# Row maxima, reciprocals and one set of expert weights, held for VectorE in PSUM instead of SBUF

**Profiler page.** How to read it: one execution, slowest core, us unless ns; L and a number is a source line. 1 busy time by engine, 2 the same in 40 slices (tenths; PEclk the granted TensorE clock), 3 DMA queues, 4 the chain that set the end, 5 groups by cost and what they waited for, 6 DMA issues and landing times.

```text
span 2875.6 us, 57664 instructions
## 1 busy us (share of the span) xinstructions
PE 1765.7 (61%) x22454; PEld 1359.4 (47%) x22454; DVE 1709.1 (59%) x4672; ACT 1211.2 (42%) x2729; POOL 1968.6 (68%) x2052
## 2 busy tenths in 40 slices
PE   7887867878736885568736885568736873002102
PEld 6656754656525654456535654456525652002001
DVE  1236855875666765666666865765666765573322
ACT  4433644555424553455424653445424551222110
POOL 0003777777777777777777777777777777777775
PEclk9998988989768987789668987789768986555556
DMA  2101231232222222232222222232222212222121
GB/s 104 66 34 55 85 119 51 87 118 87 52 87 86 85 85 55 87 118 87 53 86 86 85 85 55 86 118 86 53 86 86 85 51 55 52 52 52 51 51 36
DMA packets 75612, 215.51 MB, mean 75 GB/s; under 512 B 36425, under 2 KB 37834, under 8 KB 71344
## 3 DMA queue, kind: packets, MB, share of 16 engines
q0 software_dynamic: 65536, 134.35, 18.1%
q1 hardware_dynamic: 7728, 78.59, 7.3%
q10 hardware_dynamic: 2176, 0.52, 0.1%
HBM read 212.80 MB, written 0.52 MB: 74 GB/s over the span
## 4 chain that ended last, share of the span: by engine, by line
POOL 65%; issue 21%; PE 7%; DVE 4%; ACT 1%; DMA 1%; POOLq 0%; SPq 0%; DVEq 0%
POOL ring L1427 65%; PE ps L371 6%; PE ps L374 1%; DMA ring<-in_table,idx 1%; DVE modes L1004 1%; DVE kv L985 1%; ACT ring L829 0%; DVE ring L983 0%; DVE oneh L1219 0%; DVE oneh L1203 0%; DVE oneh L1221 0%; DVE sims L1224 0%; DVE sims L1206 0%; DVE oneh L1201 0%; SPq L349 0%
## 5 line engine op out<-in xcount | busy, mean ns | idle before, releaser
L1427 POOL DMA_INDIRECT ring<-in_table,idx x2048 | 1968.4, 961 | 882.5 <-issue 622.9
L985 DVE TENSOR_REDUCE kv<-ring 128x128 f32<-128x2048 f32 x128 | 464.4, 3636 | 281.0 <-ACT ring L829 277.6
L829 ACT ACTIVATE ring<-ring,wts 128x128 f32<-128x128 f32 x1264 | 376.3, 394 | 563.8 <-DMA ring<-in_table,idx 559.2
L371 PE MATMUL ps<-w_now,mixed 128*48 128x128 f32 x768 | 143.0, 370 | 211.5 <-ACT mixed L736 211.5
L371 PE MATMUL ps<-modes,fw_now 128*32 128x16 f32 x9216 | 125.6, 190 | 208.8 <-DVE modes L1004 187.0
L371 PEld LDWEIGHTS ps<-cst,pixT 128*128 128x128 f32 x2048 | 244.1, 200 | 12.4 <-issue 11.5
L1004 DVE TENSOR_TENSOR modes<-modes,ps 64x576 f32<-64x576 f32 x128 | 148.3, 1159 | 169.8 <-PE ps L371 167.7
L371 PE MATMUL ps<-cst,pixT 128*128 128x96 f32 x2048 | 244.8, 283 | 0.2
L371 PE MATMUL ps<-zxT,cst 128*128 128x512 f32 x512 | 228.3, 599 | 22.0 <-ACT zxT L736 22.0
L371 PEld LDWEIGHTS ps<-w_now,mixed 128*48 128x48 f32 x768 | 127.5, 174 | 220.2 <-ACT mixed L736 214.9
L371 PEld LDWEIGHTS ps<-modes,fw_now 128*32 128x32 f32 x9216 | 108.0, 115 | 252.1 <-DVE modes L1004 218.6
(11 more groups left out here) (184 smaller groups left out, 2848.6 us busy)
## 6 DMA issues: line engine op xcount, KB each, us to landing
fw_now<-in_fw SPq DMA_DIRECT2D x32, 2304.0 KB, 9.7
ring<-in_table,idx POOLq DMA_INDIRECT x2048
cst<-in_const SPq DMA_DIRECT2D x1, 568.5 KB, 3.8
img_in<-in_x SPq DMA_DIRECT2D x8, 64.0 KB
pk_s<-in_pk SPq DMA_DIRECT2D x1, 512.0 KB
out_h<-res ACTq DMA_DIRECT2D x8, 64.0 KB, 2.5
wq_s<-in_wq SPq DMA_DIRECT2D x2, 130.0 KB
w_all<-in_w1s SPq DMA_DIRECT2D x1, 256.0 KB
```

The lines of the kernel that those rows point to most:

```text
L371: return nc.tensor.matmul(out_, lhsT, rhs, start=start, stop=stop, **kw)
L829: ins = nc.scalar.activation(rows, rows, ACT.Copy, scale=wts[:, k * K + m:k * K + m + 1])
L985: v.tensor_reduce(kv[:, k * P:(k + 1) * P], strided(ring, slot * K * P, [(1, P), (P, K)]), AX.X, ALU.add).then_inc(slots, 1)
L1427: pool.indirect_dma_start(out=ring[:, o:o + P], out_offset=None, in_=table, in_offset=bass.IndirectOffsetOnAxis(ap=idx[:, k * K + m:k * K ...
```

**Timings so far.**

| | before |
|---|---|
| median of three runs | 2880.48 us |
| the profiled execution: its time, and the span in the trace | 2877.43 us, 2875.6 us |
| GpSimd busy | 1968.6 us (68%) |
| TensorE, VectorE, ScalarE busy | 1765.7, 1709.1, 1211.2 us |
| share of the chain that ended last: GpSimd, issue, TensorE, VectorE | 65%, 21%, 7%, 4% |
| GpSimd waiting for its first row numbers | 258.6 us, once |
| GpSimd waiting for a place in the ring | 0.9 us, three times |
| granted TensorE clock, mean | 0.79 of full speed |

**Computes.**

```python
# first attention
scores = jnp.where(j >= i, -jnp.inf, scores)
scores = jnp.where(i == 0, 0.0, scores)
att = jax.nn.softmax(scores, axis=-1)
att = jnp.where(i == 0, 0.0, att)
...
# product-key memory: 16 table rows for each token and head, weighted and summed
k = jnp.einsum('bnhk,bnhkd->bnhd', kv_scores, keys_table[ind])
v = jnp.einsum('bnhk,bnhkd->bnhd', kv_scores, values_table[ind])
# second attention, over k and v
sim = jnp.where(causal, sim, neg)
attn = jax.nn.softmax(sim, axis=-1)
```

**Patch.** Row maxima and reciprocals are written to PSUM: those of the first attention into bank 6, where its scores stood, those of the second into bank 1. The row sums stay in SBUF. The weights of piece 6 are copied to PSUM bank 5, where the first attention's values stood before ScalarE took them, so VectorE now waits for that (`v1`) ahead of piece 6. The tail's two softmaxes, and the pieces after the loop, are as before.

```diff
-        red = sb("red", 96)
+        red = sb("red", 32)
...
+        ROWS, V_BANK = ((BANKS[0]["scores"] - 1) * BANK, 3 * HE * K + 3 * K), (BANKS[0]["v"][1] - 1) * BANK
...
-            def weights_near(ks, seq):
-
-                seq.add(v.tensor_copy(dve_words(WEIGHTS, [(1, len(ks) * K)]), wts[:, ks[0] * K:(ks[-1] + 1) * K]))
-                seq.so_far(dve)
-                return {k: dve_words(WEIGHTS + i * K, [(1, K), (0, P)]) for i, k in enumerate(ks)}
+            def weights_near(ks, seq, at):
+
+                seq.add(v.tensor_copy(dve_words(at, [(1, len(ks) * K)]), wts[:, ks[0] * K:(ks[-1] + 1) * K]))
+                seq.so_far(dve)
+                return {k: dve_words(at + i * K, [(1, K), (0, P)]) for i, k in enumerate(ks)}
...
-                seq.add(v.tensor_reduce(red[:, 48 * i:48 * i + 16], rows, AX.X, ALU.max))
-                seq.so_far(dve)
-                v.tensor_tensor(rows, rows, strided(red, 48 * i, [(1, 16), (0, S)]), ALU.subtract).then_inc(att[i]["dve"], 1)
+                seq.add(v.tensor_reduce(dve_words(ROWS[i], [(1, 16)]), rows, AX.X, ALU.max))
+                seq.so_far(dve)
+                v.tensor_tensor(rows, rows, dve_words(ROWS[i], [(1, 16), (0, S)]), ALU.subtract).then_inc(att[i]["dve"], 1)
...
-                total, inverse = red[:, 48 * i + 16:48 * i + 32], red[:, 48 * i + 32:48 * i + 48]
+                total, inverse = red[:, 16 * i:16 * i + 16], dve_words(ROWS[i] + 16, [(1, 16)])
...
-                v.tensor_tensor(rows, rows, strided(red, 48 * i + 32, [(1, 16), (0, S)]), ALU.mult).then_inc(att[i]["dve"], 1)
+                v.tensor_tensor(rows, rows, dve_words(ROWS[i] + 16, [(1, 16), (0, S)]), ALU.mult).then_inc(att[i]["dve"], 1)
...
-                wseq = Steps(weights_seq, 3, 0 if g_last is None else g_last + 1)
+                wseq = Steps(weights_seq, 4, 0 if g_last is None else g_last + 1)
...
-                def pieces(turn, ks, near=()):
+                def pieces(turn, ks, near=(), at=WEIGHTS):
                     if turn is not None:
-                        weights = weights_near(near, wseq) if near else {}
+                        weights = weights_near(near, wseq, at) if near else {}
...
-                pieces(g_rank, later[1])
+                if g_rank is not None:
+                    reached(dve, att[0]["act"], ATT_ACT[0], "v1", g)
+                pieces(g_rank, later[1], later[1], V_BANK)
```

**Forecast.** GpSimd's gathers were taken to set the pace. Piece 6 (13.3 us) and the softmaxes (13.2) made 26.5, counted as 24 since 8 to 9 of the 35 us excess stay: 2856.5 us, range 2850 to 2865.

**Outcome.** New time over old: 0.9914, so faster.

The changed kernel took 2856.52 us (median of six runs, 2853.16 to 2858.4) against 2881.09 us for the kernel before in the same sessions: 24.6 us less, ratio 0.9914, 95% interval 0.9901 to 0.9927. It is faster by more than 0.2%.

What follows compares the result with a forecast made beforehand.

Steps and rivals of the forecast that it cites:

- What bounds the kernel: From first row numbers to near the end, GpSimd sets the pace: 2048 gathers averaging 0.961 us, 622.9 us of issue.
- The memory of the operand, not the speed of the operation: Beside piece 6: multiply still 2.29 us with weights in PSUM, but its gather takes 0.94 us instead of 2.84.
- The sum: Piece 6 (13.3 us) and softmaxes (13.2 us), seven groups each, together 26.5 us; counted as 24, all on the gather chain.
- its last step: From 26.5 us to 24, because 8 to 9 of the 35 us gather excess belong to pieces after the loop.
- The seven multiplies: Piece 6 in the seven groups that have it under gathers: 1.90 us each, 13.3 us.
- The softmaxes: Four softmax operations of one group: 0.79, 0.70, 0.15 and 0.25 us, so 1.9 a group, 13.2 over seven.
- the 35 us: Excess hidden in the mean of all gathers, 2048 x 0.017 us, on which the change acts.
- 8 to 9: Part of the 35 us, in us, at pieces after the loop, multiplied from SBUF as before, so not gained.
- The added wait: Before piece 6, for ScalarE's second value copy: piece 6 and masked scores 3 to 4 us later, absorbed by VectorE's 13.8 idle.
- The strongest way to a slower kernel: Later softmax delays Fourier work and ranking; GpSimd waits for ring places, 4 us in each of seven groups, ending near 2885.

**Why the prediction was right in time, and which of its steps were rough.**

**The cause.** The kernel got faster by 24.6 us (2881.1 to 2856.5) because 35 operations of VectorE (28 subtractions and multiplications of 128x1024 in the two softmaxes, seven multiplies of 128x2048) no longer read two operands from SBUF while GpSimd gathers. Such an operation holds a gather: an undisturbed one takes 0.944 us, with the next issued 0.30 us behind it, and one issued during such a multiply took up to 3.1 us in the kernel before. GpSimd's chain of 2048 gathers is the time of the kernel from its first row numbers on. Before, the gathers were busy 1968.4 us, of which 35.1 lay above 0.944 us each (the holds); after, 1942.3 with 9.0. In eight kernels that differ in what VectorE reads from where, in copies and in a wait, with holds from 9.0 to 55.8 us, the median time less the holds lies between 2844.1 and 2847.5 us. The time follows the holds almost one for one, wherever in the loop they lie.

**What bounds the kernel: right.** The prediction had GpSimd's gathers set the pace, so that every microsecond of a hold is one of the kernel. GpSimd never waited for a place in the ring in the changed kernel, and with the weights of 33 further multiplies back in SBUF the kernel lost 45 us, with 45.1 us of holds at them.

**The memory of the operand, not the speed of the operation: right.** The prediction had the multiply take as long from PSUM, and the gather beside it shrink to 0.94 us. The multiply takes 2.27 us from SBUF and 2.29 from PSUM. A gather issued in it took 2.84 and 0.94. With every step, copy and wait of the change kept and only the words in SBUF, the kernel took 2869.6 us, 13 more than the change. The 94 gathers issued during operations with one operand in PSUM took 0.94 or 0.95 us each in the changed kernel. The Trainium skill, page SBUF — State Buffer, section "Who interferes with whom", states that a VectorE instruction with two SBUF inputs contends with a GpSimd instruction that reads SBUF; the gathers here take their row numbers from SBUF, and the trace agrees, with 0.94 against 2.84 us. It also says there that a VectorE instruction with at most one SBUF input, outside its two-port modes, doesn't contend: the reductions over 1024 elements from SBUF, with gathers of 0.94 or 0.95 us beside them, agree too.

**The sum: near in total (24 forecast, 24.6 measured), rough in its terms, and its last step luck.** The seven multiplies were taken at 1.90 us each, 13.3 in all, and had cost 13.9 (the first of them is not piece 6 but piece 8 of the first group, at 2.25). The softmaxes were taken at 1.9 us a group from one group, 13.2 in all, and had cost 11.0: the same subtraction held a gather by 0.04 us in one group and by 0.79 in another. So the two terms were 24.9 and not 26.5. The prediction then went from 26.5 to 24 by way of the 35 us that all gathers take above their usual length, less 8 to 9 for the multiplies that stay in SBUF. But 35 less 8 to 9 is 26 to 27: no term of the prediction stands behind the last 2.5 us, and that they landed at 24 is luck. The 8 to 9 was good (8.8 before and 8.5 after, one of the eight multiplies in the loop and not behind it), and all holds together fell by 26.1 us.

**The step that was missing: a hold has no fixed price.** The prediction treated 1.90 us as what a multiply costs. It is what a multiply costs at one place of GpSimd's rhythm, in which a gather starts every 1.25 us. A gather issued during the operation ends 0.81 us after it, so the price is the operation's end plus 0.81, less what the gather would have ended at. With the moved words in SBUF but in the order of the change, with its copy and its wait, the multiply began 0.03 to 0.06 us behind a gather's start in five of seven groups and cost 0.96 us; the kernel was 10 us faster than before (2869.6 us) with no further operand out of SBUF. Three short copies ahead of it put it 0.66 us later behind the weight copy (0.97 against 0.31 us), so that it began 0.44 to 1.15 us behind a gather's start, and brought the seven holds from 8.9 to 11.8 us (the time was 2872.6, with runs that overlap those without the copies). With the wait alone and no copy it began 0.14 to 0.27 us ahead of a gather in five groups, the seven holds were 12.8 us, the time 2873.9. The sums of the two last were forecast from the rule, as 12 and 13 us; in each, two of the seven groups cost otherwise than forecast. So about 10 us were to be had by order alone, which the prediction did not see; from there PSUM gave 13 more by the medians. (These two and the 24.6 us differ by 1.7, as the kernel before took 2881.1 us beside the change and 2879.4 beside the experiments. By the holds the shares are 9.8 and 16.3 of 26.1 us.) The gain from the order does not come on top of the gain from PSUM: where nothing is held, the place in the rhythm is worth nothing.

The halves did not add up either. Piece 6 alone in PSUM gave 11.8 us, the softmax words alone 8.4, together 20.2 against 22.8 by the same runs of the kernel before; in holds 13.6 and 9.7, together 23.3 against 26.1. Part of it is seen: with the softmax words alone the seven multiplies met the rhythm at worse places and cost 15.2 us instead of 13.9.

**The added wait: right.** The prediction let piece 6 and the softmax behind it come 3 to 4 us later and called that absorbed. VectorE stood 3.3 us on average ahead of the weight copy, 23.1 us over seven groups. Nothing of it shows in the time. In one group it idled 13.5 us for a transfer some 60 us later, as before (13.8). The strongest way to a slower kernel, that the later softmax would stop GpSimd at the ring, did not come.

**What to carry to other kernels.**

Where GpSimd's gathers set the pace, the gathers' durations are the first thing to read: almost every one above the usual length names the VectorE operation that ends 0.8 us before it does. Move one of that operation's operands, best the small one, to PSUM, even at the price of a copy and a wait, as long as VectorE has idle time before its results are needed; here 1.9 to 2.25 us of gather time came back for each operation of 2.3 us, and nothing to 0.9 us for one of 1.2 us.

Price such a move by all holds summed over the whole trace, not by one instance times the count, and expect untouched operations to change their price too. A control with the same order but the old memory is what separates the move from the shift in phase; here the shift alone was worth 10 us.

**What the runs showed of the hardware that I had not expected.**

A gather that is already under way when the two-operand operation begins was usually not held: in the kernel with the moved words in SBUF, one begun 0.05 us ahead of the multiply took 0.94 us, and one begun 0.07 us behind it 3.03 us. But the border isn't sharp. With only the softmax words in PSUM, one gather began 1.06 us ahead of the recorded start of the multiply, while VectorE was still at the two copies in front of it, and was held all the same, until 0.82 us past the multiply's end:

```profile
742.98 1.27 DVE L1054 COPY pix<-ps 64x512 f32<-64x512 f32 x2
743.12 4.15 POOL L1428 DMA_INDIRECT ring<-in_table,idx  x1 [0.30 <-issue]
744.18 2.27 DVE L984 TENSOR_TENSOR ring<-ring,wts 128x2048 f32<-128x2048 f32 x1
```

That gather lost 3.21 us, more than the multiply lasts; in another group of that kernel one that began 0.37 us ahead of the multiply lost 2.53. Three more were held though they began 0.07 to 0.09 us ahead, one of them in the kernel before (3.19 us, beside piece 8 of the first group). All five multiplies stand right behind copies from PSUM. It looks as if a queued operation can claim its second read before it is recorded as running; no run isolates this, and it stays open.

The Trainium skill, page SBUF — State Buffer, section "SBUF: two separate sides", states that whichever instruction starts first gets the port pair that VectorE and GpSimd share for its whole length. On VectorE's side most of the trace agrees: a gather issued 0.05 us or more into the multiply ended 0.81 or 0.82 us after the multiply's end. By recorded starts the five above do not. On the gather's side the trace differs: a multiply of two SBUF operands that began 0.05 us behind a gather's start took its usual 2.29 us, and didn't wait for the gather's 0.94 us to end.

VectorE pays next to nothing for the contention. Multiplies with both operands in SBUF that began within 0.03 us of a gather's start took up to 2.35 us, and in all but one case that gather was not held; all others took 2.27 to 2.29 us, as did those with weights in PSUM at any place. The gather beside one grew by up to 3.2 us. In the kernel after, at piece 9 of the first group:

```profile
490.34 2.35 DVE L984 TENSOR_TENSOR ring<-ring,wts 128x2048 f32<-128x2048 f32 x1
490.37 0.95 POOL L1430 DMA_INDIRECT ring<-in_table,idx  x1 [0.30 <-issue]
491.62 1.89 POOL L1430 DMA_INDIRECT ring<-in_table,idx  x1 [0.30 <-issue]
```
